# One core, attention between two mixtures of experts: probabilities summed by query on VectorE, weighing and normalising on ScalarE, extra products on TensorE

## What was changed

`keep_running` issues matmuls of the identity by itself into a PSUM bank that is not in use; such products are put at 12 places in TensorE's stream, before or behind its waits. In the scores by query, the first block of each group is scored three times instead of once, into the same columns (every pass of it carries `start=True`, so the sum starts anew). `add_outputs` weighs the first expert's rows on VectorE as before, while ScalarE weighs the second's in place, and VectorE adds these four tiles in one addition. In `project`, ScalarE normalises (scale and shift) in VectorE's place. In `attend`, the sums of the probabilities by query were products with ones of all 160 columns of each block; now VectorE adds the columns that blocks of a group share into `key_sums`, and ones multiply these (160 columns for a group of three, 128 for one of two) and the first and last 32 columns of the group alone. These products of group t stand behind the scores of group t+2, and VectorE takes the outputs of 256 queries when those products of their last group are done.

```diff
+def keep_running(nc, k, unused, n):
+
+    for _ in range(n):
+        nc.tensor.matmul(unused, k.ident[:], k.ident[:], start=True, stop=True)
...
 
+                keep_running(nc, k, xT_ps[1][:, 0:P], 6)
                 turn(0)
...
                     nc.tensor.transpose(b1_ps[:], b1_rows_sb[:], k.ident[0:E2 * FC, 0:E2 * FC]).then_inc(b1_turned, 1)
+                keep_running(nc, k, xT_ps[0][:, 0:P], 10)
                 pe.wait_ge(up_to_ready, 1)
                 nc.tensor.matmul(sum_ps[:], k.ones[:], up_to[:, NT - 1], start=True, stop=True)
                 nc.tensor.matmul(cum_ps[:], k.ones[:], up_to[:], start=True, stop=False)
                 nc.tensor.matmul(cum_ps[:], k.not_later[:], chosen[:], start=False,
                                  stop=True).then_inc(counts_ready, 1)
+                keep_running(nc, k, xT_ps[0][:, 0:P], 8)
+                pe.wait_ge(in_slot_ready, 1)
+                keep_running(nc, k, xT_ps[0][:, 0:P], 6)
...
                 last.then_inc(found_ready, 1)
+                keep_running(nc, k, xT_ps[0][:, 0:P], 8)
...
-def add_outputs(nc, dve, k, g, first_added):
-
+def weigh_second(nc, act, k, g, weighed):
+
+    act.wait_ge(k.got_loaded[g], 16 * TOPK)
+    for t in range(g * PART, (g + 1) * PART):
+        last = nc.scalar.activation(k.got[:, 1, t], k.got[:, 1, t], ACT.Copy, scale=k.weight[:, 1, t:t + 1])
+    last.then_inc(weighed, 1)
+
+
+def add_outputs(nc, dve, k, g, first_added, weighed):
+
+    part = slice(g * PART, (g + 1) * PART)
     dve.wait_ge(k.got_loaded[g], 16 * TOPK)
-    for j in range(TOPK):
-        for t in range(g * PART, (g + 1) * PART):
-            last = nc.vector.scalar_tensor_tensor(k.xs[:, t], k.got[:, j, t], k.weight[:, j, t:t + 1],
-                                                  k.xs[:, t], ALU.mult, ALU.add)
-        if j == 0:
-            last.then_inc(first_added, 1)
-            dve.wait_ge(first_added, g + 1)
-    return last
+    for t in range(g * PART, (g + 1) * PART):
+        last = nc.vector.scalar_tensor_tensor(k.xs[:, t], k.got[:, 0, t], k.weight[:, 0, t:t + 1],
+                                              k.xs[:, t], ALU.mult, ALU.add)
+    last.then_inc(first_added, 1)
+    dve.wait_ge(first_added, g + 1)
+    dve.wait_ge(weighed, g + 1)
+    return nc.vector.tensor_tensor(k.xs[:, part], k.xs[:, part], k.got[:, 1, part], ALU.add)
...
+                keep_running(nc, k, y_bank[:, 0:P], 8)
                 m_turn(m_x_in[0], m_loaded[0], 1)
...
+                if out is not None:
+                    for g in range(NT // PART):
+                        weigh_second(nc, act, k, g, weighed)
...
+def shared_columns(t):
+
+    return SPAN - QB + (len(GROUPS[t]) - 2) * QB
+
+
+def last_group(c):
+
+    return next(t for t, blocks in enumerate(GROUPS) if BPC * (c + 1) - 1 in blocks)
...
-                def normalize(g):
+                def shifts(g):
                     dve.wait_ge(scale_ready, g + 1)
-                    for t in range(PART * g, PART * g + PART):
-                        last = nc.vector.tensor_scalar(n1[:, t], k.xs[:, t], k.mv[:, t, 0:1], scale[:, t:t + 1],
-                                                       ALU.subtract, ALU.mult)
-                    last.then_inc(n1_ready, 1)
+                    nc.vector.scalar_tensor_tensor(shift[:, chunk(g)], k.mv[:, chunk(g), 0], -1.0, scale[:, chunk(g)],
+                                                   ALU.mult, ALU.mult).then_inc(shift_ready, 1)
...
+                def normalize(g):
+                    act.wait_ge(shift_ready, g + 1)
+                    for t in range(PART * g, PART * g + PART):
+                        last = nc.scalar.activation(n1[:, t], k.xs[:, t], ACT.Identity, bias=shift[:, t:t + 1],
+                                                    scale=scale[:, t:t + 1])
+                    last.then_inc(n1_ready, 1)
...
+                weigh_second(nc, act, k, 0, weighed)
+                weigh_second(nc, act, k, 1, weighed)
+                normalize(0)
+                weigh_second(nc, act, k, 2, weighed)
+                chunk_T(0)
+                normalize(1)
+                weigh_second(nc, act, k, 3, weighed)
+                chunk_T(1)
+                take_v(0)
+                normalize(2)
+                spread_q(0)
+                chunk_T(2)
+                take_v(1)
+                normalize(3)
+                spread_q(1)
+                chunk_T(3)
+                take_v(2)
+                spread_q(2)
+                take_v(3)
+                spread_q(3)
...
+                pe.wait_ge(k.got_loaded[0], 16 * TOPK)
+                keep_running(nc, k, nT_ps[1][:, 0:P], 14)
                 chunk_T(0)
...
+                pe.wait_ge(nT_ready, NCH)
+                keep_running(nc, k, nT_ps[1][:, 0:P], 10)
...
-                    for i, b in enumerate(blocks):
+                    for i, b in [(0, blocks[0])] * TWICE + list(enumerate(blocks)):
...
                     for i, b in enumerate(GROUPS[t]):
-                        parts = pieces(b)
+                        parts = pieces(b * QB, b * QB + SPAN)
                         if parts[-1][0] not in opened and parts[-1][0] >= 2:
                             pe.wait_ge(att_ready, parts[-1][0] - 1)
-                        for x in range(2):
-                            for c, off, at, size in parts:
-                                for g in range(NG):
-                                    last = nc.tensor.matmul(ps[rows(g), 6 + c % 2, x * QC + at:x * QC + at + size],
-                                                            s.ones_bd[:] if x else s.v_bd[:, b, g],
-                                                            prob[t % 2][:, g, i * SPAN + off:i * SPAN + off + size],
-                                                            start=(c not in opened), stop=True, skip_group_check=True)
-                                opened.add(c)
-                        last.then_inc(summed, 1)
+                        for c, off, at, size in parts:
+                            for g in range(NG):
+                                nc.tensor.matmul(ps[rows(g), 6 + c % 2, at:at + size], s.v_bd[:, b, g],
+                                                 prob[t % 2][:, g, i * SPAN + off:i * SPAN + off + size],
+                                                 start=(c not in opened), stop=True, skip_group_check=True)
+                            opened.add(c)
+                    n, b0 = len(GROUPS[t]), GROUPS[t][0] * QB
+                    for i, at in ((0, 0), (n - 1, SPAN - QB)):
+                        last = sum_keys(prob[t % 2][:, :, i * SPAN + at:i * SPAN + at + QB], b0 + i * QB + at, QB) or last
+                    last.then_inc(summed, 1)
+
+                def sum_keys(src, start, size):
+
+                    last = None
+                    for c, off, at, wide in pieces(start, start + size):
+                        for g in range(NG):
+                            last = nc.tensor.matmul(ps[rows(g), 6 + c % 2, QC + at:QC + at + wide], s.ones_bd[:],
+                                                    src[:, g, off:off + wide], start=False, stop=True,
+                                                    skip_group_check=True)
+                    return last
+
+                def by_key_sums(t):
+
+                    size = shared_columns(t)
+                    pe.wait_ge(keys_added, t + 1)
+                    sum_keys(key_sums[t % 2][:, :, 0:size], GROUPS[t][0] * QB + QB, size).then_inc(all_summed, 1)
...
+                pe.wait_ge(reduced, 2 * (N - 1))
+                keep_running(nc, k, ps[:, scores_set(N - 2), 0:P], 6)
...
+                    if t:
+                        by_key_sums(t - 1)
                     by_values(t)
+                by_key_sums(N - 1)
...
-                for c in range(NC_OUT):
-                    dve.wait_ge(summed, BPC * (c + 1))
+                def add_keys(t):
+
+                    n, src, dst = len(GROUPS[t]), prob[t % 2], key_sums[t % 2]
+                    dve.wait_ge(exp_done, 2 * t + 2)
+                    if t >= 2:
+                        dve.wait_ge(all_summed, t - 1)
+                    whole = SPAN - QB
+                    first = nc.vector.tensor_tensor(dst[:, :, 0:whole], src[:, :, QB:SPAN],
+                                                    src[:, :, SPAN:SPAN + whole], ALU.add)
+                    if n == 2:
+                        first.then_inc(keys_added, 1)
+                        return
+                    first.then_inc(pair_added, 1)
+                    third = src[:, :, 2 * SPAN:3 * SPAN]
+                    nc.vector.tensor_tensor(dst[:, :, whole:SPAN], src[:, :, SPAN + whole:2 * SPAN],
+                                            third[:, :, whole - QB:whole], ALU.add)
+                    dve.wait_ge(pair_added, sum(len(x) == UNITS for x in GROUPS[0:t + 1]))
+                    nc.vector.tensor_tensor(dst[:, :, QB:whole], dst[:, :, QB:whole], third[:, :, 0:whole - QB],
```

(60 more changed lines are left out.)

## The computation

```python
x = x + 0.5 * moe(layernorm(x))          # 2048 tokens of 128 numbers, 8 experts (4 MLP, 4 KAN), the best 2 of each token
x = x + attn(layernorm(x))               # 16 heads of 8, window of 129 keys, then an FFN of 352
x = x + 0.5 * moe(layernorm(x))          # the same experts again

def moe(x):
    probs = softmax(x @ gate_W); rw, sel = top_k(probs, 2); rw = rw / rw.sum(-1)
    return sum over the chosen experts of rw * expert(x)
def attention(x):                        # after layernorm with gain and bias
    q, k, v = rope(x @ wq), rope(x @ wk), x @ wv
    probs = softmax(where(mask, q @ k.T * 8 ** -0.5, lowest))
    return (probs @ v) @ wo
```

## The kernel as it stood

| what | value |
|---|---|
| time, median of 3 runs (lowest to highest) | 672.86 us (672.86 to 674.57) |
| the profiled execution: its own time, its span | 673.61 us, 671.8 us |
| TensorE matmul busy | 539.7 us (80%) |
| VectorE busy | 450.6 us (67%) |
| ScalarE busy | 373.9 us (56%) |
| GpSimd busy | 263.3 us (39%) |
| mean granted clock of TensorE | 0.903 |

### Its profile

The page is one execution under the profiler, slowest core; times in us unless marked ns, Lnnn a source line. Parts: engine busy times, 40 slices in busy tenths (PEclk is TensorE's granted clock), DMA queues, the critical chain, the costliest instruction groups (busy, mean ns, idle before and its releaser), DMA issues. The chain is left out here.

```text
span 671.8 us, 18348 instructions
## 1 busy us (share of the span) xinstructions
PE 539.7 (80%) x6060; PEld 469.2 (70%) x6061; DVE 450.6 (67%) x1166; ACT 373.9 (56%) x876; POOL 263.3 (39%) x305
## 2 busy tenths in 40 slices
PE   5248999999997368666999969972489999999960
PEld 4238899999986334554788855662378999999960
DVE  6744878877877488799133365548448688887855
ACT  2335889888944026600565512232368789888930
POOL 6035466666534255800000011120355566666430
PEclk9999999999999669797799978965599999999985
DMA  8972222100100300000000000069610000101106
GB/s 241 370 293 75 65 70 71 31 27 27 28 12 16 114 25 3 2 13 1 15 5 4 4 1 1 1 197 345 247 37 25 27 27 28 31 27 27 24 16 191
DMA packets 41235, 46.51 MB, mean 69 GB/s; under 512 B 7216, under 2 KB 33184, under 8 KB 40160
## 3 DMA queue, kind: packets, MB, share of 16 engines
q1 hardware_dynamic: 32224, 34.00, 15.5%
q0 software_dynamic: 4736, 9.71, 5.2%
q10 hardware_dynamic: 4224, 2.10, 1.0%
HBM read 35.69 MB, written 10.09 MB: 68 GB/s over the span
## 5 line engine op out<-in xcount | busy, mean ns | idle before, releaser
L845 PE MATMUL k_y_ps<-kan_w,k_basis 128*128 x1056 | 128.2, 281 | 8.2 <-DVE k_basis L941 6.6
L845 PEld LDWEIGHTS k_y_ps<-kan_w,k_basis 128*128 128x128 f32 x1056 | 124.6, 197 | 10.1 <-issue 9.8
L835 PE MATMUL k_z_ps<-kan_w,k_basis 128*128 x528 | 119.9, 380 | 1.2 <-issue 1.2
L1107 ACT ACTIVATE k_sig<-k_h1T 128x256 f32<-128x256 f32 x264 | 84.5, 402 | 52.9 <-DVE k_h1T L966 52.6
L835 PEld LDWEIGHTS k_z_ps<-kan_w,k_basis 128*128 128x128 f32 x528 | 97.7, 190 | 13.8 <-issue 1.6
L941 DVE SCALAR_TENSOR_TENSOR k_basis<-k_sig 128x512 f32<-128x512 f32 x132 | 85.9, 692 | 16.1 <-ACT k_sig L1107 16.1
L1100 ACT ACTIVATE k_sig<-k_h0T 128x128 f32<-128x128 f32 x280 | 59.2, 294 | 5.4 <-DVE k_h0T L929 5.4
L1670 ACT ACTIVATE got<-p_ps 128x960 f32<-128x960 f32 (+1 forms) x44 | 39.2, 944 | 27.4 <-PE p_ps L1586 27.4
L661 POOL DMA_INDIRECT y_rows<-k_y,k_rows x33 | 33.1, 1003 | 49.9 <-DVE k_y L973 32.0
L1634 DVE TENSOR_REDUCE p_minus_max<-p_ps 128x6 f32<-128x960 f32 (+1 forms) x44 | 46.0, 1117 | 5.0 <-PE p_ps L1551 4.7
L813 PE MATMUL m_z_ps<-m_xT,m_w 128*128 128x128 f32 x304 | 45.1, 296 | 4.9 <-DVE m_xT L979 2.2
(11 more groups left out here) (252 smaller groups left out, 1041.8 us busy)
## 6 DMA issues: line engine op xcount, KB each, us to landing
kan_w<-in_L_ffn_kan_sl_W_dram SPq DMA_DIRECT2D x16, 1024.0 KB, 10.0
x_rows<-got SPq DMA_DIRECT2D x4, 1024.0 KB, 12.0
mlp_w<-in_L_ffn_mlp_W_dram SPq DMA_DIRECT2D x2, 1024.0 KB, 5.7
mlp_w<-in_L_ffn_mlp_W_dram SPq DMA_DIRECT2D x8, 256.0 KB, 6.5
got<-y_rows SPq DMA_DIRECT2D x8, 256.0 KB, 4.9
got<-y_rows ACTq DMA_DIRECT2D x8, 256.0 KB, 5.3
xs<-in_L_attn_x_dram SPq DMA_DIRECT2D x4, 256.0 KB, 3.6
s_cos<-in_cos_dram SPq DMA_DIRECT2D x8, 128.0 KB
```

The costliest lines, as they stand in the source:

```text
L835: last = nc.tensor.matmul(z_ps, basis0[:, g], k.kan_w0[:, bass.ds(e, 1), g], start=(g == 0), stop=(g == G - 1))
L845: last = nc.tensor.matmul(y_ps, basis1[:, g, c], k.kan_w1[:, bass.ds(e, 1), c, g], start=(g == 0 and c == 0), stop=(g == G - 1 and c == F2 ...
L1107: ins = nc.scalar.activation(sig1[:, g], h1T[:], ACT.Sigmoid, bias=float(-GRID[g]))
```

## On the chip

Faster: a run takes 0.84% less time than it did.

The kernel after takes 668.9 us (median; 665.24 to 672.78) against 673.09 us (671.88 to 675.35) of the kernel before, run beside it. The ratio is 0.9916 with a 95% interval of 0.9890 to 0.9942: faster by 0.84%, where 16 us were forecast. In time this is some 5.7 us: so much is 0.84%, and so far apart are the two profiled executions (667.89 us with a span of 666.1 us, against 673.61 and 671.8 before); the medians lie 4.2 us apart.

The account below looks back on a forecast made before the run. The prediction took another engine to bound each stage: VectorE in project and scores by query, TensorE in scores by key. Its terms summed to about 18 us, of which it took 16 off: 657 us, range 648 to 668.

Parts of the forecast that it names:

- project: Project stage: VectorE's additions and normalisations shrink to about 8 us, some 8 us saved, of which 5 us counted.
- Output and FFN: Output and FFN stage: 2 us gained from TensorE's clock.
- second routing: Second routing, at clock 0.50: logits' second half (3.23 us) and 32 products (5.82 us) get faster; 4 us counted.
- scores by key: Scores by key and values, TensorE-bound: fewer columns multiplied by ones save 8 us over 22 groups; net gain 4 us.
- two waits: Scores by key and values: TensorE twice waits for VectorE's reciprocal before opening the next bank, costing 2 us each.
- ScalarE has room: Project: ScalarE can take the rest of VectorE's work; its queue joins the path, so 5 of some 8 us counted.
- 2 more in the experts behind it: First expert blocks behind the second routing: 2 us more gained.
- At the upper level these halve: Second routing: at the upper clock the logits' second half (3.23 us) and the 32 products (5.82 us) take half.
- capped as the forecast feared: Second routing: VectorE's normalising and the store of rows the gather waits for limit the gain to 4 us.
- Last additions: Last additions: each part falls from 2.20 us to about 1.8, 1 us gained in all.
- Scores by query: Scores by query: VectorE's work stays, so only a steadier clock is gained, 0 to 1 us.
- The rival of the forecast: Scores by query: repeated scores outrun VectorE's pace by 0.7 us per group at lower clock; 677 us, slower chance 0.07.

## Looking back

### Why the forecast had the direction right and the size wrong

**The main cause of the gain.** The kernel became faster by 0.84% (ratio 0.9916 [0.9890, 0.9942]), and this came with TensorE's extra products (products of the identity, whose results nothing reads, and scores computed three times instead of once). With the identity products and repeated scores taken out of the whole change, 674.46 us stood against 674.78 of the kernel before (0.9999 [0.9972, 1.0026]); with them, beside it on the same chip, 666.67 us (0.9866 [0.9839, 0.9894], in this second measurement of the whole change). As the only change the extra products gave 672.08 us against 673.57 (0.9976 [0.9948, 1.0004]), a gain that is not clear of the noise. In that trace the first routing, which has extra products too, took 1.6 us more and the two stages of the experts together 1.6 us more, and no cause is read from these. The extra products bring TensorE's upper level to stretches that had run at the lower one. The first FFN products (two of 512 columns each) took 2.07 us before and 1.12 us after (first two lines):

```profile
402.26 2.07 PE L1760 MATMUL f_u_ps<-f_n2T,s_w 128*128 128x512 f32 x2 [0.87 <-ACT f_n2T L1797]
...
403.61 1.12 PE L1887 MATMUL f_u_ps<-f_n2T,s_w 128*128 128x512 f32 x2 [0.87 <-ACT f_n2T L1927]
...
403.00:420.00 17.00, 16.71 (x60) 8.76 (x59) 10.26 (x31) 5.03 (x8) 2.63 (x2) 0.85 0.00 1
...
403.00:420.00 17.00, 15.12 (x61) 8.47 (x62) 11.85 (x39) 5.67 (x10) 2.76 (x2) 1.00 0.00 1
```

The last two lines are the stretch from 403 to 420 us, at clock 0.85 before and 1.00 after (length, busy us of TensorE's products and its weight loads, VectorE, ScalarE and GpSimd, granted clock, DMA share, GB/s). Output and FFN fell from 50.3 to 47.7 us, and the second routing from 10.9 to 7.9 us up to its logits; with the extra products as the only change they took 47.7 and 8.0. Without them the logits took 10.8 to 10.9 us in every kernel (7.9 to 8.9 with them), and the FFN's stage 50.3 us in two kernels and 48.9 us in two others: so 1.2 to 2.7 us of that stage are theirs. The Trainium skill, TensorE: Matmul & The Clock Gate, section "Part 1: The HAM clock gate", says that the low clock is the default and that activity releases it; the 2.07 and 1.12 us agree.

**Why it was 5.7 us and not 16: the largest saving was given back.** Three terms carry most of the miss: the scores by key (4 us forecast, a loss of 0.3 measured), project (5 and 1.5) and the second routing (4 and 1.5). The forecast took 4 us off the scores by key, because fewer columns are multiplied by ones: 8 us saved, two waits of 2 us paid. Measured, the stage went from 72.8 to 73.1 us. The gross saving was sized well: the cycle of a group fell from about 3.1 to 2.68 us, 9.0 us over 21 groups. What it was given back to was not. TensorE waits 1.80 us twice for VectorE to empty an output bank, since the sums come one group later; the groups with them took 4.68 and 5.80 us instead of 2.68, which is 5.1 us. Behind the second one TensorE's clock fell as well: 24 scores took 1.97 us instead of 1.10. Other groups of 3.2 to 3.7 us cost 3.0 us more on balance: in three of them TensorE pauses, 0.5 to 0.9 us from one product's start to the next, with no wait that the trace shows. And the first product of the next stage came 1.1 us later behind the last exponentials (6.2 against 5.1 us). That is 9.2 us in all, so with rounding the stage lost 0.3 us. With the sums put ahead of the next scores in just the two groups that wait, each took 2.92 us and the stage 67.9 us, 4.8 to 5.2 us less than the whole change without that. With the sums as the only change the stage took 69.5 us, 3.3 less than before and near the forecast: there each wait cost 2.00 us, the clock held behind the second, and no such pause stands between the groups. So the two waits were the right mechanism, and of the right size by themselves; the step that failed is that nothing else was charged against the saving. In the whole change the waits took 5.1 us rather than 4, and the slower groups and the later end, 4.1 us together, were not in the sum. The new pace is still TensorE's: in an ordinary group it is busy 2.68 of 2.68 us, its scores start right behind its own last product, 0.3 us after the exponential that they wait for has ended, and ScalarE, idle 0.85 us in each, waits for its scores.

**Project was forecast at 5 us and gained 1.5** (38.5 to 37.0). The step that failed is "ScalarE has room". VectorE's additions and normalisations did shrink from 16.4 to 8.3 us, but ScalarE got 11.7 us for them beside 10.2 us of its own. The same stretch before and after:

```profile
256.00:266.00 10.00, 8.97 (x148) 4.48 (x148) 8.23 (x14) 7.03 (x11) 6.59 (x7) 1.00 0.01 3
...
256.00:266.00 10.00, 8.82 (x270) 5.30 (x256) 5.25 (x9) 9.68 (x19) 5.97 (x5) 1.00 0.01 4
```

In these 10 us VectorE (the third busy time) is busy 5.25 us (before: 8.23) and ScalarE (the fourth) 9.68 (before: 7.03): the busiest engine changed. Of the 1.5 us, ScalarE's part alone gave 0.6 and the extra products alone 0.7.

**The second routing was forecast at 4 us, and 2 more in the experts behind it.** It gained 3.0 us up to the logits and nothing between these and the 32 products that find the rows (13.7 us both times), and lost 1.5 us from there to the experts (13.8 to 15.3). The step that failed is "At the upper level these halve", said of the logits and of the 32 products behind them: the logits shrank, the 32 products did not. They take 5.83 us after and 5.82 us before, and in a run of the whole change with the loop counts checked, whose clock stood at 1.00 through their middle, 5.84 us: 182 ns each at either level, so the clock was never what bounds them. The forecast had read a clock of 0.50 beside a long time and taken one for the cause of the other. What followed was capped as the forecast feared: the gather of rows waited for their store, which SyncE's queue issued at 459.32 us, behind a load of weights, against 458.88 before, although the logits were earlier.

```profile
459.32 12.42 DMA x_rows<-got
```

Of the 1.5 us, 0.8 lie ahead of the gather's issue and 0.7 between it and the experts' first transposition. The stretch lasted 14.3 to 15.3 us in the four kernels with identity products and 13.8 to 14.4 in the four without; why was not isolated.

**Smaller terms.** Output and FFN: 2 forecast, 2.7 measured (50.3 to 47.7). Last additions: 1 forecast, 1.6 measured (0.8 in three other kernels with the same additions), since ScalarE weighs the second rows beside VectorE's additions; 1.78 us per part instead of 2.20. Scores by query: 0 to 1 of gain forecast, 1.0 us lost. The rival of the forecast, that the repeated scores would outrun VectorE's pace at the lower clock, did not come about: the clock there became 1.00. But VectorE, busy 17.00 of 17 us in the middle of it, sets the pace, and it waited 5.9 us for TensorE's scores around the stage's start, against 4.7 before. ScalarE's part as the only change lost 2.1 us here, the extra products as the only change 0.9; the parts do not simply add. The stages of the experts moved by -2.3 and, with the first routing, +2.6 us. Kernels with the same code there, but for the range check, differ by up to 4.5 us, so no cause is read from that, and the 2 us forecast for the second experts are neither shown nor refuted by their 2.3.

What stays open: why the clock fell behind the second wait in the whole change, with or without the extra products, and not with the sums alone. A pause of TensorE (0.8 to 0.9 us from start to start) ends some 3 us ahead of that wait in the three kernels where the clock fell (the whole change with and without the range check, and without the extra products), and none with the sums alone; but a pause of that kind and the first wait left the clock at 1.00, and no run changed the pauses by themselves. Their cause is open too.

### What to carry to other kernels

A low granted clock beside a slow group is no proof that the clock bounds it: look for the same group at the other level, or take its time per product apart, before its half is put into a sum. Work that is moved to an idle engine brings the difference of the new bottleneck, and work made later by one group costs most where another stream waits for its result: follow the buffer that it frees (here an output bank), and move that one place ahead, rather than change the rest. When extra products hold up the clock, judge them by the stages in which TensorE's products lie on the chain, as the FFN (1.2 to 2.7 us) and the logits (2 to 3 us) here, and not where another engine sets the pace.

### What the runs showed of the hardware beside that

The 32 products of 128x96 float16 took 5.77 to 5.84 us in every kernel, whether the clock stood at 0.50 throughout or at 1.00 for more than half of their time. Both of their operands are read in steps of 32 numbers, 64 bytes. The Trainium skill, SBUF — State Buffer, section "Door 1: The DMA port swizzle", states that consecutive accesses run at full rate only within 16 bytes, and each step to a new line costs. That would fit a pace which the clock does not set; no run here changed the step, so it is not shown.

TensorE's clock fell in the second routing although the engine did not stand idle. In the kernel after it was busy 3.60 of 3.60 us, with products of 128 and of 8 columns, and went on at 0.50:

```profile
446.00:449.60 3.60, 3.60 (x30) 3.60 (x28) 0.60 (x4) 1.17 (x2) 2.85 (x1) 0.83 1.10 314
449.60:454.00 4.40, 4.40 (x22) 4.40 (x21) 3.69 (x14) 4.32 (x15) 0.05 (x1) 0.50 1.06 377
```

And the granted clock at a trace's start is not always a reading: the kernel before shows 1.00 in its first 50 us, but its first record of the clock lies at 53.2 us from the span's start. Eight products of the first experts take 2.05 us ahead of that and 1.12 us behind it:

```profile
49.94 2.05 PE L813 MATMUL m_z_ps<-m_xT,m_w 128*128 128x128 f32 x8 [0.97 <-DVE m_xT L979]
...
53.47 1.12 PE L813 MATMUL m_z_ps<-m_xT,m_w 128*128 128x128 f32 x8
```

So the 1.00 is no reading there, and at 0.50 up to 53.2 us the mean of 0.903 would be 0.86, an estimate from these figures; the records of the kernel after begin at 8.1 us. The Trainium skill, TensorE: Matmul & The Clock Gate, section "Seeing it yourself", warns that the clock events of a profile are not to be fully trusted; here it was the lack of them.
